# Four stages between two recurrent layers of a decoder joined into one part, pipelined over the batches

### What is the reference?

```python
x = _layernorm(x + mamba2(x))                      # the norm behind this is where the change begins
# context attention, kv from ctx_512 (4, 256, 64)
kv = ctx_512 @ W_k.T + b_k
out = jnp.einsum('bij,bjd->bid', x, kv)
sim = jnp.einsum('bid,bjd->bij', out, kv) * 256 ** (-0.5)
sim = (sim - mean) * lax.rsqrt(var + 1e-6) * ln_gamma + ln_beta
x = _layernorm(x + jax.nn.softmax(sim, axis=-1))
# factor layer, factors (8, 256, 256)
x = _layernorm(x + jnp.einsum('btd,rde->bte', x, factors) / math.sqrt(8) + bias)
# head of the bidirectional Mamba layer
h = jax.nn.gelu(jnp.einsum('blf,df->bld', x, w_in) + b_in, approximate=False)
...
```

### What was edited?

`post_norm` of the first Mamba layer, `ctx_attention`, `factor_ffn` and `bi_head` become one block, `middle`, in which each engine has a hand-written order over stages and batches, so that one batch can be in the factor layer while another is in the attention. The three post-norms in it scale x on ScalarE (scale and bias from small tiles) where VectorE did it. Of the normalisation of the similarities, mean, gamma, root and beta are applied in two fused operations for each tile where there were three passes. The factor layer's bias enters PSUM by a matmul with one row of ones. The loads, kv and the sum of the factors move to `mamba2_setup` (the sum from GpSimd to VectorE), their results wait in memory that the second layer uses later, and the selection table is built once. The setup also changes the order of its last VectorE operations.

```diff
@@ ctx_attention, factor_ffn, attention_and_ffn and bi_head go; their work comes in middle @@
+def middle(chip, h_feat, weights, name="md"):
+    nc, dram = chip.nc, chip.dram
+    kv_feat, kv_tok = chip.xa_kv_feat, chip.xa_kv_tok
+    x, x_feat = chip.x_tok, chip.x_feat
+    with ExitStack() as held:
+        part = Part(chip, name, held)
+        sb, ps, sem = part.sb, part.ps, part.sem
...
+        ps_turned = [ps(f"ps_turned{n}", [P, 512]) for n in range(3)]
+        ps_mix = ps("ps_mix", [CTX, 512])
+        ps_sim = ps("ps_sim", [P, 2, 2, SEQ])
+        ps_ff = ps("ps_ff", [P, 2, D])
+        ps_h = ps("ps_h", [P, KD, SEQ])
+        IN, SIM, MIX, OUT = range(4)
...
+        of_batch = lambda b: slice(2 * b, 2 * b + 2)
+        tokens = lambda b: slice(b * SEQ, (b + 1) * SEQ)
+        with nc.Block() as block:
+            @block.sync
+            def _(sp):
+                sp.dma_start(w_in[:, :, :], dram["bm_w_in"]).then_inc(in_loaded, 16)
+                sp.dma_start(b_in[:, :], dram["bm_b_in"]).then_inc(in_loaded, 16)
+                weights.load(sp, 0, "fm")
+            @block.tensor
+            def _(pe):
+                def turn_x(n, b):
+                    pe.wait_ge(normed[n], 2 * (b + 1))
+                    if b:
+                        pe.wait_ge(feat_ready[n], b)
+                    for k in range(KD):
+                        for h in range(HALVES):
+                            at = (k * HALVES + h) * P
+                            m = pe.transpose(ps_turned[n][:, at:at + P], x[:, 2 * b + h, k * P:(k + 1) * P], chip.ident[:, :])
+                    m.then_inc(turned[n], 1)
+                def mix(b):
+                    pe.wait_ge(feat_ready[0], b + 1)
+                    if b:
+                        pe.wait_ge(mix_kept, b)
+                    for k in range(KD):
+                        m = pe.matmul(ps_mix[:, 0:SEQ], kv_tok[:, 2 * b + k, :], x_feat[:, k, tokens(b)],
+                                      start=(k == 0), stop=(k == KD - 1))
+                    m.then_inc(mix_made, 1)
+                def similarity(b):
+                    pe.wait_ge(mix_kept, b + 1)
+                    if b >= 2:
+                        pe.wait_ge(sim_read, 2 * (b - 1))
+                    for h in range(HALVES):
+                        s = pe.matmul(ps_sim[:, b % 2, h, :], mixed[:, b, h * P:(h + 1) * P], kv_feat[:, tokens(b)],
+                                      start=True, stop=True)
+                    s.then_inc(sim_made, 1)
+                def ffn(b):
+                    pe.wait_ge(feat_ready[1], b + 1)
+                    if b:
+                        pe.wait_ge(ff_read, b)
+                    for h in range(HALVES):
+                        pe.matmul(ps_ff[:, h, :], chip.ones[0:1, :], chip.ff_bias[:, 0:D], start=True, stop=False)
+                        for k in range(KD):
+                            t = 2 * b + h
+                            m = pe.matmul(ps_ff[:, h, :], x_feat[:, k, t * P:(t + 1) * P], chip.ff_w[:, k, :],
+                                          start=False, stop=(k == KD - 1))
+                    m.then_inc(ff_made, 1)
+                def project(b):
+                    if b == 0:
+                        pe.wait_ge(in_loaded, 32)
+                    pe.wait_ge(feat_ready[2], b + 1)
+                    if b:
+                        pe.wait_ge(h_ready, KD * b)
+                    for m in range(KD):
+                        for k in range(KD):
+                            o = pe.matmul(ps_h[:, m, :], w_in[:, k, m * P:(m + 1) * P], x_feat[:, k, tokens(b)],
+                                          start=(k == 0), stop=(k == KD - 1))
+                    o.then_inc(h_made, 1)
+                turn_x(0, 0)
+                mix(0)
+                turn_x(0, 1)
+                similarity(0)
+                mix(1)
+                turn_x(0, 2)
+                similarity(1)
+                mix(2)
+                turn_x(0, 3)
+                mix(3)
+                similarity(2)
+                similarity(3)
+                turn_x(1, 0)
+                ffn(0)
+                turn_x(1, 1)
+                ffn(1)
+                turn_x(1, 2)
+                turn_x(2, 0)
+                ffn(2)
+                turn_x(1, 3)
+                project(0)
+                turn_x(2, 1)
+                ffn(3)
+                project(1)
+                turn_x(2, 2)
+                project(2)
+                turn_x(2, 3)
+                project(3)
+            @block.scalar
+            def _(act):
+                def write_feat(n, b):
+                    act.wait_ge(turned[n], b + 1)
+                    act.activation(x_feat[:, :, tokens(b)], ps_turned[n][:, :].rearrange("p (k t) -> p k t", k=KD),
+                                   ACT.Copy).then_inc(feat_ready[n], 1)
+                def keep_mix(b):
+                    act.wait_ge(mix_made, b + 1)
+                    act.activation(mixed[:, b, :], ps_mix[:, 0:SEQ], ACT.Copy, scale=D ** -0.5).then_inc(mix_kept, 1)
+                def exps(b):
+                    act.wait_ge(max_ready, b + 1)
+                    for h in range(HALVES):
+                        t = 2 * b + h
+                        act.activation(sim[:, b, h, :], sim[:, b, h, :], ACT.Exp, bias=minus_max[:, t:t + 1],
+                                       accum_out=total[:, t:t + 1]).then_inc(exp_ready, 1)
+                def gelu(b):
+                    act.wait_ge(h_made, b + 1)
+                    for m in range(KD):
+                        act.activation(h_feat[:, m, tokens(b)], ps_h[:, m, :], ACT.Gelu,
+                                       bias=b_in[:, m:m + 1]).then_inc(h_ready, 1)
+                def scale(n, which, b):
+                    act.wait_ge(shift_ready[n], b + 1)
+                    for t in (2 * b, 2 * b + 1):
+                        act.activation(x[:, t, :], x[:, t, :], ACT.Identity, scale=rstd[:, n, t:t + 1],
+                                       bias=shift[:, n, t:t + 1]).then_inc(normed[which], 1)
+                scale(IN, 0, 0)
+                scale(IN, 0, 1)
+                for b in range(BATCH):
+                    write_feat(0, b)
+                    keep_mix(b)
+                    if b + 2 < BATCH:
+                        scale(IN, 0, b + 2)
+                exps(0)
+                exps(1)
+                scale(MIX, 1, 0)
+                write_feat(1, 0)
+                exps(2)
+                scale(MIX, 1, 1)
+                write_feat(1, 1)
+                exps(3)
+                scale(MIX, 1, 2)
+                write_feat(1, 2)
+                scale(OUT, 2, 0)
+                write_feat(2, 0)
+                scale(MIX, 1, 3)
+                write_feat(1, 3)
+                gelu(0)
+                scale(OUT, 2, 1)
+                write_feat(2, 1)
+                gelu(1)
+                scale(OUT, 2, 2)
+                write_feat(2, 2)
+                gelu(2)
+                scale(OUT, 2, 3)
+                write_feat(2, 3)
+                gelu(3)
+            @block.gpsimd
+            def _(pool):
+                def root(n, b):
+                    two = of_batch(b)
+                    pool.wait_ge(stats_ready[n], 2 * (b + 1))
+                    pool.tensor_scalar(var_eps[:, n, two], mean_var[:, n, two, 1], 1e-6 if n == SIM else LN_EPS, None,
+                                       ALU.add).then_inc(eps_added[n], 1)
+                    pool.wait_ge(eps_added[n], b + 1)
+                    pool.tensor_tensor(rstd[:, n, two], var_eps[:, n, two], chip.minus_half[:, 0:2],
+                                       ALU.pow).then_inc(rstd_ready[n], 1)
+                    if n != SIM:
+                        pool.wait_ge(minus_ready[n], b + 1)
+                        pool.wait_ge(rstd_ready[n], b + 1)
+                        pool.tensor_tensor(shift[:, n, two], minus_mean[:, n, two], rstd[:, n, two],
+                                           ALU.mult).then_inc(shift_ready[n], 1)
+                twice = weights.twice
+                pool.memset(twice[:, :, :], 0.0).then_inc(weights.twice_ready, 1)
+                pool.wait_ge(weights.twice_ready, 1)
+                for k in range(KD):
+                    pool.tensor_scalar(twice[:, k, k * P:(k + 1) * P], chip.ident[:, :], 2.0, None, ALU.mult)
+                for n, b in ((IN, 0), (IN, 1), (IN, 2), (IN, 3), (SIM, 0), (SIM, 1), (SIM, 2), (MIX, 0), (SIM, 3), (MIX, 1),
+                             (MIX, 2), (OUT, 0), (MIX, 3), (OUT, 1), (OUT, 2), (OUT, 3)):
+                    root(n, b)
+            @block.vector
+            def _(dve):
+                then_wait = in_turn(dve, turn)
+                pairs = [0]
+                def stats(n, b, of):
+                    for h in range(HALVES):
+                        dve.bn_stats(raw[:, n, 2 * b + h, :], of(h)).then_inc(raw_ready, 1)
+                    for h in range(HALVES):
+                        dve.wait_ge(raw_ready, 2 * pairs[0] + h + 1)
```

(164 more changed lines are left out.)

162 lines of the change are left out of this document (25 added, 137 removed).

### What does the profiler show before the change?

The page is one execution under the profiler, slowest core; times in us unless marked ns, Lnnn a source line. Parts: engine busy times, 40 slices in busy tenths (PEclk is TensorE's granted clock), DMA queues, the critical chain, the costliest instruction groups (busy, mean ns, idle before and its releaser), DMA issues. The chain is left out here.

```text
span 1582.0 us, 23362 instructions
## 1 busy us (share of the span) xinstructions
PE 1403.0 (89%) x7312; PEld 916.7 (58%) x7312; DVE 1097.8 (69%) x1679; ACT 947.7 (60%) x1976; POOL 808.3 (51%) x634
## 2 busy tenths in 40 slices
PE   4899999999999954685999998599998999999984
PEld 2588787777777723233555563255555855556653
DVE  5466666776666637277999937889996666564645
ACT  6577777767777611255998914599893334543431
POOL 5587887777878733501898930089896100000001
PEclk8899999999999955697999999799999999999995
DMA  4111111111111020101000000110001200000001
GB/s 175 48 35 33 33 33 33 34 34 34 33 33 35 11 70 0 66 0 60 1 1 1 1 1 0 66 58 1 1 1 34 75 1 1 1 1 1 1 1 33
DMA packets 19626, 42.72 MB, mean 27 GB/s; under 512 B 4604, under 2 KB 7876, under 8 KB 18788
## 3 DMA queue, kind: packets, MB, share of 16 engines
q1 hardware_dynamic: 19556, 41.83, 8.0%
HBM read 40.58 MB, written 1.05 MB: 26 GB/s over the span
## 5 line engine op out<-in xcount | busy, mean ns | idle before, releaser
L930 POOL TENSOR_TENSOR m2h_G<-m2h_G,m_cb 128x768 f32<-128x768 f32 x128 | 233.5, 1824 | 78.5 <-ACT m2h_G L966 78.5
L1122 DVE SCALAR_TENSOR_TENSOR m2h_conv<-m2h_ps_x,m_vec,m2h_conv 128x506 f32<-128x506 f32 (+2 forms) x192 | 143.0, 745 | 118.7 <-ACT m2h_conv L976 110.4
L966 ACT ACTIVATE m2h_G<-m2h_ps_diff,m_minus_cum_tok 128x256 f32<-128x256 f32 (+1 forms) x512 | 173.3, 422 | 29.6 <-PE m2h_ps_diff L1042 29.1
L1581 POOL TENSOR_TENSOR bmr_state<-bmr_state,bmr_c_row 128x512 f32<-128x512 f32 x128 | 159.7, 1277 | 25.1 <-DVE bmr_state L1642 25.0
L1581 POOL TENSOR_TENSOR fmr_state<-fmr_state,fmr_c_row 128x512 f32<-128x512 f32 x128 | 159.4, 1273 | 25.3 <-DVE fmr_state L1642 25.2
L117 POOL TENSOR_SCALAR ran_ln_var_eps<-ran_ln_mean_var 128x2 f32<-128x2 f32 x4 | 1.0, 254 | 284.7 <-DVE ran_ln_mean_var L110 284.7
L1701 PE MATMUL bmr_ps_y<-bmr_state,ident 128*128 128x512 f32 x256 | 126.5, 594 | 0.2
L1701 PE MATMUL fmr_ps_y<-fmr_state,ident 128*128 128x512 f32 x256 | 126.5, 594 | 0.2
L1009 PE MATMUL m2h_ps_out<-m_wo,m2h_hidden 128*128 (+1 forms) x512 | 120.7, 379 | 0.0
L1642 DVE TENSOR_TENSOR_SCAN fmr_state<-fmr_decay,fmr_ps_inp 128x512 f32<-128x512 f32 x96 | 110.2, 1199 | 11.6 <-PE fmr_ps_inp L1689 8.2
L1642 DVE TENSOR_TENSOR_SCAN bmr_state<-bmr_decay,bmr_ps_inp 128x512 f32<-128x512 f32 x96 | 110.2, 1199 | 11.6 <-PE bmr_ps_inp L1689 8.2
(11 more groups left out here) (398 smaller groups left out, 3557.4 us busy)
## 6 DMA issues: line engine op xcount, KB each, us to landing
m2h_w<-in_m_w SPq DMA_DIRECT2D x64, 256.0 KB, 2.6
raw_w<-in_ra_w SPq DMA_DIRECT2D x8, 768.0 KB, 6.4
m_wo<-in_m_wo SPq DMA_DIRECT2D x1, 4096.0 KB, 13.2
af_factors<-in_L_ffn_factors SPq DMA_DIRECT2D x1, 2048.0 KB, 9.3
raw_w_r<-in_ra_w_r SPq DMA_DIRECT2D x8, 176.0 KB, 4.2
x_feat<-in_x_feat SPq DMA_DIRECT2D x1, 1024.0 KB, 4.9
x_tok<-in_x_tok SPq DMA_DIRECT2D x1, 1024.0 KB, 15.3
bm_w_xz<-in_fm_w_xz SPq DMA_DIRECT2D x1, 1024.0 KB, 5.9
```

Of the source, the lines that this page charges most:

```text
L930: pool.tensor_tensor(G[:, q, b, :, :], G[:, q, b, :, :], chip.m2_cb[:, 2 * half + b, :].unsqueeze(1).to_broadcast([P, 2, M2_BLOCKS]), ALU. ...
L966: e = act.activation(G[:, q, b, h, lo:hi], ps_diff[:, n % 2, lo:hi], ACT.Exp, bias=chip.m2_minus_cum_tok[:, 4 * half + 2 * b + j, h, bass. ...
L1122: m = dve.scalar_tensor_tensor(out=out, in0=ps_x[:, :].rearrange("p (b t) -> p b t", b=2)[:, :, 0:SEQ - back], scalar=chip.m2_vec[:, bass. ...
L1581: pool.tensor_tensor(state[:, j, :], state[:, j, :], c_row[:, S % 2, :], ALU.mult).then_inc(read_ready, 1)
```

### What were the times without the change?

| what | value |
|---|---|
| time, median of 3 executions | 1584.27 us (1583.56 to 1584.37) |
| the profiled execution's own time | 1584.66 us |
| its span in the profile | 1582.0 us |
| mean granted TensorE clock | 0.934 |
| busy: PE, DVE, ACT, POOL | 1403.0, 1097.8, 947.7, 808.3 us |
| issue to landing, m_wo (4096 KB) in the setup | 13.2 us |
| issue to landing, af_factors (2048 KB) in the context attention | 9.3 us |

### What was expected?

Nothing saturated, but a chain of blocks whose engines wait for each other: 12 + 32 + 10 + 3 x 7 + 2 + 2 = 79 us against 101, less about 4 us in the setup, net about 18: 1566 us, between 1556 and 1575.

### Faster or slower?

The kernel now needs 1.1% less time.

The changed kernel takes 1565.5 us (median of 4 executions, 1560.6 to 1568.85) against 1583.91 us before; the ratio is 0.9886, 95% interval 0.9856 to 0.9916. The profiled execution took 1568.85 us, with a span of 1567.1 us against 1582.0 us. Of the four executions it was the slowest, with a mean granted clock of 0.940; the two last ones had 0.945.

A forecast was written before the change was run, and what follows sets the result against it.

The forecast's parts named there:

- the three block borders and the drain of each block's last batch: Between the four stages from norm to projection: claimed to leave the chain, within a gain of about 22 us.
- first similarities after 12 us: Start of the new part: statistics, root, scaling, transposes and two small products before the first similarities, some 12 us.
- then VectorE is the limit for about 32 us: Attention in the new part: VectorE works about 8 us for a batch, with one factor-layer addition falling in between.
- a drain of 10 us and three batches of 7 us: Tail of the new part: drain about 10 us, then scaling, transposes, evacuation, projection and gelu, about 7 us per batch.
- the setup gives 4 us back: Setup: 2 MB of factors land ahead of the output weights, scalings start 6 to 7 us later, last product about 4.
- 4 for borders: New part: 2 us for the border after the three last batches, and a further 2 us in the sum.
- the net 18 us: Whole kernel: gain of about 22 us in the new part, less what the setup gives back.
- the 7 us of a batch: Tail, each of the last three batches: scaling, transposes, evacuation, a projection of 9.6 us / 4, and gelu.

### Why was the prediction right?

**The main cause.** The gain is the work taken out of a chain of four stages, not the pipelining over the batches. The four stages kept as separate blocks, with only their loads, the key-value product, the factor sum and the selection table moved out of the chain, took 1566.45 us, where the whole change took 1565.5 us and the kernel before 1583.9 us. The stretch from the first statistics of the norm to the first matmul of the next setup fell from 101.2 us to 83.5 us by that alone, and to 83.1 us with everything. Two waits carry it: 12.0 us between the norm's last features and the attention's first product (loads, then the key-value product) became 1.2 us, and 5.5 us ahead of the projection (its weights) became 0.8 us. The second building of the selection table gives about 1.1 us more. The prediction had named these together with the three block borders and the drain of each block's last batch; removing borders and drains brought nothing net in this form of the new block.

**Where the pipelining went.** It works, and it is paid for by what came with it. With the new block run stage after stage the stretch was 91.5 us; the overlap takes 8.4 us from that. But this stage-ordered form is 8.0 us longer than the four hoisted blocks, which scaled on VectorE and added the bias there: 9.1 us shorter up to the factor product and 17.1 us longer behind that point. There the 16 bias instructions keep TensorE busy for 9.6 us, and the factor products take 16.6 us instead of 9.0 us, at a granted clock of 0.50 (1.2 GHz). Two effects of 8 us cancel. They need not: with the norms' scalings given back to VectorE the overlapped block took 1548.65 us, 17.8 us less than the four hoisted blocks. So the finding is on the change as written, not on pipelining as such.

**The step "first similarities after 12 us".** Right: the prediction put the first similarities some 12 us behind the start. VectorE's first statistics are at 560.3 us, those of the first similarities at 571.4 us, 11.1 us.

**The step "then VectorE is the limit for about 32 us".** Near in its length, and partly for another reason. From 571.4 us to the last statistics of the attention's norm at 600.7 us pass 29.3 us. The forecast was four batches of 8 us of work on VectorE; it is busy 23.1 us in this stretch, 5.8 us for a batch. The rest is waiting, above all 4.2 us for the second and third similarities, which TensorE makes. In the later half VectorE is the limit: it is busy 12.84 of the 15 us from 586 to 601 us.

**The step "a drain of 10 us and three batches of 7 us".** The mechanism was right (a drain behind the attention, then a tail held by ScalarE's single order) and the size was not. From 600.7 us to the first gelu at 615.8 us it took 15.1 us, and to the last one, at 641.4 us, another 25.6 us, or 10.9, 7.2 and 7.5 us for a batch. The sum of these was 40.7 us where 31 were forecast. The timeline of ScalarE shows the single order that was named, gelu, scaling, features, and then a wait for TensorE:

```profile
615.81 0.84 ACT L318 ACTIVATE bm_h_feat<-md_ps_h,md_b_in 128x256 f32<-128x256 f32 x2 [1.13 <-PE md_ps_h L264]
616.54 1.08 ACT L324 ACTIVATE x_tok<-x_tok,md_shift,md_rstd 128x256 f32<-128x256 f32 x2
618.37 0.60 ACT L301 ACTIVATE x_feat<-md_ps_turned 128x512 f32<-128x512 f32 x1 [0.75 <-PE md_ps_turned L223]
626.71 0.84 ACT L318 ACTIVATE bm_h_feat<-md_ps_h,md_b_in 128x256 f32<-128x256 f32 x2 [7.74 <-PE md_ps_h L264]
```

and TensorE's shows what was priced too low:

```profile
619.06 2.07 PE L252 MATMUL md_ps_ff<-late,x_feat 128*128 128x256 f32 x4
621.06 1.22 PE L249 MATMUL md_ps_ff<-late,ones 1*128 1x256 f32 x2
622.21 2.08 PE L252 MATMUL md_ps_ff<-late,x_feat 128*128 128x256 f32 x4
...
635.79 1.11 PE L223 MATMUL md_ps_turned<-ident,x_tok 128*128 128x128 f32 x4 [1.90 <-ACT x_tok L324]
637.59 3.78 PE L264 MATMUL md_ps_h<-x_feat,md_w_in 128*128 128x256 f32 x8 [0.69 <-ACT x_feat L301]
```

The projection of a batch was put at 9.6 / 4 = 2.4 us, a price from a run of matmuls that was mostly at the higher clock; it took 3.78 us twice. The last batch's factor product, with its bias rows, stands between the first and the second projection. With the gelu of three batches moved behind the next batch's scaling, the tail from the first projection to the next setup fell from 30.9 to 16.6 us, and the kernel to 1552.8 us: 5.1 us were TensorE's idle time and 9.2 us its busy time, with the granted clock at 0.98 instead of 0.61. In the changed kernel the clock did rise in the first projection (four transposes at 617.67 us took 0.66 us, against 1.06 at 611.68), but TensorE had just waited 1.90 us for ScalarE's scaling, and from 619 us on the products run at the lower clock again (2.07 us for four instructions). With the scaling done early the wait isn't there, and the same four took 1.13 us:

```profile
614.76 0.60 PE L223 MATMUL md_ps_turned<-ident,x_tok 128*128 128x128 f32 x4
615.29 0.69 PE L249 MATMUL md_ps_ff<-late,ones 1*128 1x256 f32 x2
615.91 1.13 PE L252 MATMUL md_ps_ff<-late,x_feat 128*128 128x256 f32 x4
```

That the new order raised the clock is measured; that it did so by removing this one wait is not shown. With the bias rows left out TensorE still waited 2.08 us and 1.90 us at such places, and the products behind both waits ran at the higher clock; only behind one more wait of 1.90 us did they run at the lower one. The Trainium skill, "TensorE: Matmul & The Clock Gate", section "What's actually happening", says that the throttled clock is the normal state and that activity lifts it. The traces bear this out only in part: with the new block run stage after stage the clock stayed at 0.50 through 35.4 us in which TensorE was busy 30.4 us.

**The step "the setup gives 4 us back".** The size was near (2.5 us at its last product, 40.30 us against 37.76), the reason was wrong. It was argued that 2 MB of factors delay the output weights and so ScalarE, and that the factor sums mostly fit VectorE's idle 6.82 us. The weights did come later, but the first scaling at 24.95 us was only 3.5 us behind the 21.49 us of before. The sums did not fit: they ran from 15.23 to about 24.5 us, and the softplus step behind them began at 24.51 us instead of 19.21 us. The addition of 1024 elements took 4.73 us, beside GpSimd's selection that ended at 22.79 us; a subtraction of that size took 1.22 us later in the setup, when GpSimd was idle. The Trainium skill, "SBUF — State Buffer", section "SBUF: two separate sides", states that a VectorE operation with two SBUF inputs and a GpSimd operation that reads SBUF exclude one another for a whole instruction; the trace agrees (22.79 us plus about 1.1 us is the end of the addition at 23.86 us, and of the three selections, 3.8 us each by their median, the one that overlaps the first addition's end took 5.69 us). The convolution was 3.8 us late (29.01 us against 25.17) and the last product 2.5 us; the 1.3 us between them were won back where the last VectorE operations had been exchanged, though no run has that exchange alone.

**The sum.** 12 + 32 + 10 + 21 and 4 for borders made 79 us for the new part; measured were 83.1 us and 0.7 us of barrier ahead of it. VectorE's part was 2.7 us too long in the forecast, the tail 9.7 us too short, and the first step and the borders together about 2 us too long, with the barrier counted among the borders. Set against 4 us for the setup instead of 2.5, the net 18 us met the measured 18.4 us of the medians (14.9 us in the profiled execution, the slowest of four, with a clock of 0.940 against 0.945). So the number is closer than its terms: errors of opposite sign cancelled in part, and that is luck.

**The scalings on ScalarE.** The prediction counted them in the 7 us of a batch and named ScalarE's single order, but it had no term for what moving them from VectorE costs. They are a loss here: with the scalings given back to VectorE the kernel took 1548.65 us, 17 us less than the changed kernel, and the stretch 64.7 us. One took 0.40 us on VectorE and 0.59 us on ScalarE, which is small. Three of the twelve pairs stand behind a gelu that waits for TensorE, while VectorE sat idle 20.7 us for the factor product; moving only those three ahead of the gelu already took 12.7 us from the kernel.

**What stays open.** Leaving the bias rows out of the changed kernel (alone, with all else as it was) took 18.4 us from the stretch (1550.64 us), of which the rows' own time is 8.9 us; the rest goes with a clock that rose earlier. No run holds the clock fixed, so the two parts aren't separated. What lifted the clock earlier in one kernel than in another stays open too. Nor do the runs separate the fused passes over the similarities, the scalings on ScalarE and the joining into one block: all lie in the 9.1 us that the stage-ordered form gains ahead of the factor product.

### What carries over to other kernels?

Before pipelining a chain of stages, list what each border waits for: loads, constants and products that need nothing of the chain can leave it at once, and here that was the whole net gain. When stages are then overlapped, check each engine's single order for an instruction that waits for the slowest partner ahead of one that could already run: reordering three pairs of steps was worth 13 us. Price short matmuls at the clock that the trace grants in that place, and read the clock again after each change of order: here it moved with the order and carried most of what the reordering gained.

### What did the runs show of the hardware that was not expected?

- The same 59 matmuls took 21.8 us at a mean granted clock of 0.61 and 12.6 us at 0.98, with only the order of ScalarE's steps changed; together with 5.1 us less waiting on TensorE that made 14.3 us.
- The granted clock stayed at 0.50 through 35.4 us in which TensorE was busy 30.4 us (the block run stage after stage), while with the bias rows left out the products behind TensorE's waits of 2.08 us and 1.90 us still ran at the higher level.
- A bias row of one partition costs more than half of a full product: its two instructions of 1x256 took 1.22 us at the lower clock beside 2.08 us for the four of 128x256 that do the product of a tile.
- An addition of 128x1024 on VectorE took 4.73 us beside a GpSimd selection, a subtraction of that size 1.22 us without one, and the selection grew from 3.83 to 5.69 us in turn.
